# Output stage: the gathered part is added by an accumulating DMA between a ScalarE scale and a VectorE add

## What was changed

ScalarE scales the cosine product out of PSUM into `stage` at step 4. GpSimd then issues a DMA that adds the gathered part from DRAM to that buffer; the issue stands in GpSimd's order behind the gather nine steps on. VectorE adds only the sine product, at step 10 in place of 8. The two products with -1/D that give minus the mean go from VectorE to ScalarE. The plain load of the gathered part is gone, and TensorE waits for the two banks of a tile apart. The later steps of a tile move from 10, 11, 13, 14, 16 to 12, 13, 15, 16, 17. New semaphores (`o_cosine`, `o_added1`, `o_mean1`, `o_mean2`) are declared as the others are.

```diff
--- before.py
+++ after.py
@@ -203,7 +203,7 @@
         v_stored = [sem(f"v_stored{n}") for n in range(3)]
         mv_loaded = [sem(f"mv_loaded{n}") for n in range(2)]
         ox_loaded = [sem(f"ox_loaded{n}") for n in range(2)]
-        oc_loaded = [sem(f"oc_loaded{n}") for n in range(4)]
+        oc_added = [sem(f"oc_added{n}") for n in range(4)]
         o_stored = [sem(f"o_stored{n}") for n in range(4)]
 
         block = ctx.enter_context(nc.Block())
@@ -370,10 +370,6 @@
             sp.dma_start(bias[:, 1, :], row(beta)).then_inc(s["rows_bias_loaded"], 16)
 
             def out_loads(n, r):
-
-                sp.wait_ge(o_stored[n % 4], n // 4 * 16)
-                sp.wait_ge(s["combined_stored"], n * 16 + 16)
-                sp.dma_start(stage[:, 2 + n % 4, :], dram_rows(combined, n, P)).then_inc(oc_loaded[n % 4], 16)
 
                 sp.wait_ge(s["o_stats2"], freed(n, 2))
                 sp.dma_start(stage[0:r, n % 2, :], dram_rows(x, n, r)).then_inc(ox_loaded[n % 2], 16)
@@ -434,6 +430,15 @@
                     .then_inc(s["chunk_indexed"], 1)
                 return surplus
 
+            def add_combined(step):
+                i, at_step = step // PER_TILE, step % PER_TILE
+                for n, j, at in in_flight(at_step, i, OUT_STEPS, 6) if step >= 0 else ():
+                    if at == 5:
+                        pool.wait_ge(s["o_added1"], done(n))
+                        pool.wait_ge(s["combined_stored"], n * 16 + 16)
+                        pool.dma_start(stage[:, 2 + n % 4, :], dram_rows(combined, n, P), accum_op=ALU.add)\
+                            .then_inc(oc_added[n % 4], 16)
+
             def gather_tile(seq, surplus):
                 at = seq % 2 * PER_TILE
                 pool.wait_ge(s["chunk_indexed"], done(seq))
@@ -447,6 +452,8 @@
                         out=plain(row_ring[k % RING]), out_offset=None, in_=table,
                         in_offset=bass.IndirectOffsetOnAxis(ap=index_slots[:, at + k:at + k + 1], axis=0)
                     ).then_inc(landed[k % RING], 16)
+                    if seq >= OUT_SEQ:
+                        add_combined((seq - OUT_SEQ) * PER_TILE + k - RING)
                 with pool.If(surplus > 0):
                     first, end = surplus_range(pool, seq)
                     with pool.Fori(first + PER_TILE, end) as c:
@@ -465,12 +472,14 @@
             surplus = lay_out(0)
             for seq in range(0, TILES):
                 surplus = gather_tile(seq, surplus)
+            for step in range(OUT_LOOPS * PER_TILE - RING, (OUT_LOOPS + 1) * PER_TILE):
+                add_combined(step)
 
 
         @block.scalar
         def _(act):
             for name in ("g_x_hi", "g_kept", "chunk_rounded", "q_rect", "q_root",
-                         "q_kept", "m_hi", "o_hi", "o_root1", "o_root2", "o_scaled2"):
+                         "q_kept", "m_hi", "o_hi", "o_root1", "o_root2", "o_scaled2", "o_added1", "o_mean1", "o_mean2"):
                 act.sem_inc(s[name], LEAD)
             extras_done = act.alloc_register("act_extras")
             act.reg_mov(extras_done, 0)
@@ -630,9 +639,18 @@
                 act.wait_ge(s["o_products"], freed(n, 2))
                 act.copy(operands[:, 2 * slot, :], turned_banks[slot][:, :]).then_inc(s["o_hi"], 1)
 
+            def o_scale(n):
+                act.wait_ge(s["o_cosine"], done(n))
+                act.wait_ge(s["o_norm_ready"], done(n))
+                act.wait_ge(o_stored[n % 4], n // 4 * 16)
+                act.activation(stage[:, 2 + n % 4, :], banks[3 + 2 * (n % 2)][:, :], ACT.Copy,
+                               scale=stats[:, 4 + n % 2, 4:5]).then_inc(s["o_added1"], 1)
+
             def o_root(n, j, which):
                 st = stats[:, j, :]
                 act.wait_ge(s[f"o_stats{which}"], done(n))
+                act.activation(st[:, 1:2], st[:, 0:1], ACT.Copy, scale=-1.0 / D).then_inc(s[f"o_mean{which}"], 1)
+                act.wait_ge(s[f"o_mean{which}"], done(n))
                 act.activation(operands[:, 5 + n % 2, :], stage[:, 2 + j, :], ACT.Square, bias=st[:, 1:2],
                                accum_out=st[:, 2:3]).then_inc(s[f"o_squared{which}"], 1)
                 act.wait_ge(s[f"o_squared{which}"], n + 1)
@@ -658,11 +676,13 @@
                     for n, j, at in in_flight(k, i, OUT_STEPS, 6):
                         if at == 3 and not after_last(n + 1):
                             o_round(n + 1, (n + 1) % 2)
-                        if at == 10:
+                        if at == 4:
+                            o_scale(n)
+                        if at == 12:
                             o_root(n, n % 4, 1)
-                        if at == 13:
+                        if at == 15:
                             o_root(n, n % 4, 2)
-                        if at == 16:
+                        if at == 17:
                             o_last(n, n % 4, TAIL if after_last(n + 1) else P)
                 if i < OUT_LOOPS:
                     extra_chunks(i + OUT_SEQ, surplus)
@@ -1028,34 +1048,23 @@
                 link(dve.reciprocal(st[:, 7:8], st[:, 6:7]))
                 dve.tensor_scalar(st[:, 4:6], pair, st[:, 7:8], None, ALU.mult).then_inc(s["o_norm_ready"], 1)
 
-            def less_mean(link, j, total):
-
-                link(total)
-                return dve.tensor_scalar(stats[:, j, 1:2], stats[:, j, 0:1], -1.0 / D, None, ALU.mult)
-
             def o_mix(n, j):
                 z, slot = stage[:, 2 + j, :], n % 2
-                link = linked("mix_linked", n, 2)
                 dve.wait_ge(s["o_products"], done(n))
-                dve.wait_ge(s["o_norm_ready"], done(n))
-                dve.wait_ge(oc_loaded[j], n // 4 * 16 + 16)
-                link(dve.scalar_tensor_tensor(z, banks[3 + 2 * slot][:, :], stats[:, 4 + slot, 4:5], z,
-                                              ALU.mult, ALU.add))
-                total = dve.scalar_tensor_tensor(z, banks[4 + 2 * slot][:, :], stats[:, 4 + slot, 5:6], z,
-                                                 ALU.mult, ALU.add, accum_out=stats[:, j, 0:1])
-                less_mean(link, j, total).then_inc(s["o_stats1"], 1)
+                dve.wait_ge(oc_added[j], n // 4 * 16 + 16)
+                dve.scalar_tensor_tensor(z, banks[4 + 2 * slot][:, :], stats[:, 4 + slot, 5:6], z,
+                                         ALU.mult, ALU.add, accum_out=stats[:, j, 0:1]).then_inc(s["o_stats1"], 1)
 
             def o_affine(n, j):
                 z, st = stage[:, 2 + j, :], stats[:, j, :]
-                link = linked("affine_linked", n, 4)
+                link = linked("affine_linked", n, 3)
                 dve.wait_ge(s["o_root1"], done(n))
                 link(dve.reciprocal(st[:, 3:4], st[:, 2:3]))
                 link(dve.scalar_tensor_tensor(z, z, st[:, 1:2], bias[:, 0, :], ALU.add, ALU.mult))
                 link(dve.scalar_tensor_tensor(z, z, st[:, 3:4], bias[:, 1, :], ALU.mult, ALU.add))
                 dve.wait_ge(ox_loaded[n % 2], n // 2 * 16 + 16)
-                total = dve.scalar_tensor_tensor(z, z, 0.0, stage[:, n % 2, :], ALU.max, ALU.add,
-                                                 accum_out=st[:, 0:1])
-                less_mean(link, j, total).then_inc(s["o_stats2"], 1)
+                dve.scalar_tensor_tensor(z, z, 0.0, stage[:, n % 2, :], ALU.max, ALU.add,
+                                         accum_out=st[:, 0:1]).then_inc(s["o_stats2"], 1)
 
             def o_factors(n, j):
                 st = stats[:, j, :]
@@ -1079,11 +1088,11 @@
                             o_split(n + 1, (n + 1) % 2)
                         if at == 3:
                             o_norm(n, n % 2)
-                        if at == 8:
+                        if at == 10:
                             o_mix(n, n % 4)
-                        if at == 11:
+                        if at == 13:
                             o_affine(n, n % 4)
-                        if at == 14:
+                        if at == 16:
                             o_factors(n, n % 4)
                 if summing:
                     extra_chunks(i + OUT_SEQ, surplus)
@@ -1099,7 +1108,7 @@
         @block.tensor
         def _(pe):
             for name in ("g_x_turned", "g_summed", "bins_used", "chunk_summed", "gcn_summed", 
-                         "v_summed", "q_summed", "m_summed", "o_turned", "o_normed", "o_products"):
+                         "v_summed", "q_summed", "m_summed", "o_turned", "o_normed", "o_cosine", "o_products"):
                 pe.sem_inc(s[name], LEAD)
             pe.sem_inc(s["extra_summed"], LEAD)
             extras_done = pe.alloc_register("pe_extras")
@@ -1353,12 +1362,15 @@
                                 o_turn(n + 1, (n + 1) % 2)
                             pe.wait_ge(s["o_split"], done(n))
 
-                            pe.wait_ge(s["o_stats1"], freed(n, 2))
+                            pe.wait_ge(s["o_added1"], freed(n, 2))
                             o_norms(n, slot)
```

(9 more changed lines are left out.)

## What the kernel has to compute

```python
# x: (6250, 512); 106,250 edges (src, dst), sorted by dst
Q = relu(x @ Wq + bq);  V = x @ Wv + bv
Q = relu(layer_norm(Q)); H = pi / (2 m) * sum(Q, 1)**2          # m = 2 (max - min) of sum(Q, 1)**2
cosQ, sinQ = Q * cos(H), Q * sin(H)
out  = cosQ @ (cosQ.T @ V) + sinQ @ (sinQ.T @ V)
norm = cosQ @ cosQ.sum(0) + sinQ @ sinQ.sum(0) + eps
gcn  = segment_sum((x @ Wg)[src] * dinv[src] * dinv[dst], dst) + bg
z = relu(layer_norm(out / norm + gcn + V, gamma, beta))
result = layer_norm(x + z)
```

## The kernel as it stood

| | before |
|---|---|
| time, median of 3 (lowest to highest) | 1853.28 us (1850.29 to 1859.52) |
| profiled execution: its own time | 1844.56 us |
| profiled execution: its span | 1842.7 us |
| TensorE matmuls busy | 1622.2 us, 88% |
| VectorE busy | 1579.1 us, 86% |
| ScalarE busy | 959.5 us, 52% |
| GpSimd busy | 1023.2 us, 56% |
| chain that ended last | PE 43%, DVE 43%, issue 5%, DMA 3%, ACT 2%, POOL 2% |

### Its profile

One profiled execution on the slowest core, in us unless ns is written; L12 is line 12 of the kernel. 1 busy time (PEld: TensorE's weight loads), 2 busy tenths in 40 slices (PEclk: granted clock), 3 DMA queues, 4 the chain that ended last, 5 costly groups with the idle time before them and its releaser, 6 DMA issues.

```text
span 1842.7 us, 26402 instructions
## 1 busy us (share of the span) xinstructions
PE 1622.2 (88%) x7707; PEld 1236.5 (67%) x7707; DVE 1579.1 (86%) x4322; ACT 959.5 (52%) x1789; POOL 1023.2 (56%) x1008
## 2 busy tenths in 40 slices
PE   5888983899999999699999999997999989899895
PEld 4556661677777777377777777765777666677664
DVE  7999993888888888788887988877899989989896
ACT  2222212555555555466665666655566656566564
POOL 0000004677777777577776678874566556566560
PEclk9999995899999999799999899998899989999898
DMA  6445568788888888678887688876677767777673
GB/s 224 155 165 173 178 240 295 248 294 292 280 290 281 288 286 300 204 236 254 254 264 228 202 252 258 265 240 192 200 238 228 243 206 223 224 232 227 205 244 90
DMA packets 179592, 433.09 MB, mean 235 GB/s; under 512 B 24558, under 2 KB 26218, under 8 KB 179432
## 3 DMA queue, kind: packets, MB, share of 16 engines
q0 software_dynamic: 71120, 233.10, 41.8%
q1 hardware_dynamic: 87180, 159.65, 25.9%
q10 hardware_dynamic: 21132, 38.50, 5.5%
HBM read 354.13 MB, written 77.03 MB: 234 GB/s over the span
## 4 chain that ended last, share of the span: by engine, by line
PE 43%; DVE 43%; issue 5%; DMA 3%; ACT 2%; POOL 2%; SPq 1%; DVEq 1%; POOLq 0%; ACTq 0%
PE bank L1111 9%; PE bank L1112 9%; PE bank L1113 8%; PE bank L1195 7%; DVE stage L794 7%; PE bank L1197 7%; DVE rows L839 5%; DVE split L839 5%; DVE one_hot L835 3%; DVE stage L790 3%; DVE stage L1053 2%; DVE stage L1056 2%; DVE stage L1044 2%; DVE stage L1042 2%; DVE operands L803 1%
## 5 line engine op out<-in xcount | busy, mean ns | idle before, releaser
L446 POOL DMA_INDIRECT split<-scaled_g,index_slots x490 | 546.6, 1115 | 319.9 <-PE bank L1197 203.0
L446 POOL DMA_INDIRECT rows<-scaled_g,index_slots x392 | 437.9, 1117 | 156.9 <-issue 95.5
L525 ACT CAST split<-split 128x512 fp32r<-128x512 f32 x490 | 302.3, 620 | 347.5 <-PE bank L1197 187.1
L1195 PE MATMUL bank<-split,one_hot 128*128 128x512 f32 x882 | 377.1, 428 | 106.3 <-DVE split L839 51.3
L839 DVE TENSOR_TENSOR split<-split 128x512 fp32r<-128x512 f32 x490 | 337.6, 689 | 52.0 <-ACT split L525 26.6
L525 ACT CAST split<-rows 128x512 fp32r<-128x512 f32 x392 | 240.4, 618 | 162.8 <-PE bank L1197 115.2
L1111 PE MATMUL bank<-weights,operands 128*128 128x512 f32 x784 | 320.5, 409 | 4.2 <-DMA operands<-turned_x 4.2
L1195 PEld LDWEIGHTS bank<-split,one_hot 128*128 128x128 f32 x882 | 168.9, 191 | 227.7 <-issue 82.2
L835 DVE TENSOR_SCALAR one_hot<-node_id,dst_slots 128x128 fp32r<-128x128 f32 x882 | 253.2, 287 | 76.6 <-PE bank L1197 42.4
L1112 PE MATMUL bank<-weights,operands 128*128 128x512 f32 x784 | 313.2, 400 | 0.0
L1113 PE MATMUL bank<-weights,operands 128*128 128x512 f32 x784 | 312.7, 399 | 0.0
(11 more groups left out here) (201 smaller groups left out, 2508.4 us busy)
## 6 DMA issues: line engine op xcount, KB each, us to landing
turned_x<-operands SPq DMA_DIRECT2D x49, 512.0 KB, 3.0
operands<-turned_x SPq DMA_DIRECT2D x49, 512.0 KB
stage<-values SPq DMA_DIRECT2D x98, 256.0 KB
stage<-in_x SPq DMA_DIRECT2D x96, 256.0 KB, 2.6
scaled_g<-nodes SPq DMA_DIRECT2D x49, 256.0 KB, 3.6
own_rows<-scaled_g SPq DMA_DIRECT2D x49, 256.0 KB
values<-stage ACTq DMA_DIRECT2D x49, 256.0 KB
combine<-values SPq DMA_DIRECT2D x49, 256.0 KB
```

What stands on the lines that cost most here:

```text
L446: pool.indirect_dma_start(out=plain(row_ring[k % RING]), out_offset=None, in_=table, in_offset=bass.IndirectOffsetOnAxis(ap=index_slots[:, ...
L525: act.copy(hi_ring[k % SPLIT], plain(row_ring[k % RING])).then_inc(s["chunk_rounded"], 1)
L1195: pe.matmul(gcn_banks[seq % 2][:, :], one_hot[:, slot, :], hi_ring[slot], start=k == 0, stop=False, skip_group_check=True)
```

## Expected

The prediction took VectorE and TensorE to bound the output stage, with TensorE capping the gain: a tile falls from 11.6 to about 11.0 us, 0.6 us x 49 = 30 us, so 1853 - 30 = 1823 us, range 1796 to 1862 us.

## Measured

The edit cost 0.94% of the run time.

The change made the kernel slower: 1871.35 us (median of 6, 1867.4 to 1875.49) against 1854.14 us for the kernel before (median of 6), a ratio of 1.0094 with a 95% interval of 1.0067 to 1.012. The profiled execution took 1874.06 us, with a span of 1872.2 us.

A forecast was written before the change was run, and what follows sets the result against it.

The forecast's parts named there:

- What VectorE gives up: Output stage: each tile's VectorE work loses one 128x512 pass (0.748 us) and two small products, together 1.06 us, 52 us over 49 tiles.
- TensorE lets a tile fall to about 11.0 us: Output stage: TensorE caps the gain; a tile took 11.1 us at full clock and was expected to fall from 11.6 us.
- At 60% it has room: Output stage: ScalarE, busy about 60%, can take a scale of about 0.582 us and two small instructions per tile.
- The strongest way to the other side: Output stage: accumulating DMA 2 us late per tile, tile grows 0.9 us net, kernel 1898 us; slower by over 0.5%: 0.19.

## Review

### Why the prediction was wrong

The kernel was forecast at 1823 us, faster by 30 us, in a range of 1796 to 1862 us; it took 1871.35 us. The main cause: the change moves the later steps of every output tile by two (the last one by one), and there they meet the steps of the neighbour tiles in another order. With the same moved work, but the later steps six steps after their old places, the ratio was 0.9828 in place of 1.0094. One meeting could be shown by itself: an older tile's second square and root now stand ahead of the next tile's rounding in ScalarE's order, at the same step. ScalarE runs in order and is tied to VectorE by three buffers for rounded chunks, so VectorE, relieved of work, waited for ScalarE's roundings: 70 us in 550 us of the output stage, against 11 before. With those two pieces of ScalarE work exchanged, and nothing else, the loss went (ratio 0.9985). That is 1.1 of the 2.7 points; the rest lies in the other places.

- What VectorE gives up was forecast at 1.06 us a tile, 52 us in all. This nearly held: its busy time fell from 1579.1 to 1534.0 us, 45 us.
- That TensorE lets a tile fall to about 11.0 us was forecast. It can fall to 10.71 us: with the later steps six steps after their old places, where they meet the other tiles' steps as they did before, the same moved work took 1815.88 us against 1849.6 (ratio 0.9828). TensorE was then busy for 99% of a stretch at full clock, and for 96% of the three behind it. The forecast gain of 1.6% was there to be had, in another order.
- "At 60% it has room", said of ScalarE, is the step that failed. The share was right (63 to 65% after) and the conclusion was not: room on average is not room in the steps where the work was put, and VectorE's waits for ScalarE's roundings, put at nothing, came to 70 us. At ScalarE's 68 to 73% in the best order there was no loss. The scale and the minus mean go in beside the square and root of an older tile, the rounding of the next tile and the final scale.
- The new steps were not priced at all. In the kernel before, with both products left on VectorE, they alone gave a ratio of 1.0137, as much as the whole change. There the final scale waited 56 us for factors that were made one step ahead in place of two, and the same two pieces met at step 3; how that loss divides between the two wasn't tried.
- The strongest way to the other side was an accumulating DMA that lands late. In the kernel after, where the sine addition stands at step 10, VectorE waited 0.5 us for it in 550 us. With the DMA, and so the gathered part, left out, the kernel still was slower (ratio 1.0115). The DMA does bear on it indirectly: with the old steps VectorE waited 98 us for it and the ratio was 1.0461, so this form of the change cannot keep the old steps. Part of that is the place of the issue, which came 3.7 us or more after the end of ScalarE's scale in most tiles.
- ScalarE's waits for VectorE misled as well. The kernel after has 35 us of ScalarE waiting for the norm factors ahead of its scale; with the scale one step later that wait went and the kernel got slower (ratio 1.0198), since the wait passed on to the final scale, 51 us. With the exchange the wait stayed (36 us), and the loss went all the same.

The Trainium skill, in "PSUM — Partial Sum Buffer", section "Engine vs sequencer instructions", says that the queues of ScalarE, VectorE and GpSimd are strictly first in, first out. The trace agrees: ScalarE stood idle for 0.83 us before its scale at 1560.93 us and rounded the next chunk only behind it, at 1561.52 us, though that chunk's gather had been issued at 1546.86 us and the last matmul of the chunk that held its buffer before had started at 1558.72 us.

What stays open: the place of the steps was tried in a few forms, and their best order was not sought. With the exchange VectorE still waited 40 us for the chunks' rounding, and 30 us under "issue" before the same line, so the rest of the gain lies in the other places, but which one holds it wasn't tried apart.

### What to carry to other kernels

When engines run interleaved tiles in program order, write down for each engine what falls on each step, with the other tiles' steps added in, before moving work or steps; an engine at 60% can be full in the three steps that matter. Where a new transfer needs a later step, shift by a whole period (here six steps, one tile), so that the steps meet as before, and price the shift by itself. A wait of an engine off the bound is a cost only if somebody waits for that engine: read who waits for it too.

### What the runs showed of the hardware

The accumulating DMA of 256 KB took longer than the plain transfers of 256 KB for which the profile has a landing, 2.6 to 3.6 us after their issue. With the old steps, where VectorE waited for it, one was issued at 1555.93 us, and VectorE's sine addition began at 1561.10 us, 5.2 us later; over the 49 tiles the median is 5.3 us (4.2 to 6.8). GpSimd:

```profile
1555.93 1.01 POOL L439 DMA_DIRECT2D stage<-gcn_plus_values  x1
```

VectorE:

```profile
1561.10 0.75 DVE L1055 SCALAR_TENSOR_TENSOR stage<-bank,stats,stage 128x512 f32<-128x512 f32 x1 [2.34 <-DMA stage<-gcn_plus_values]
```

The Trainium skill, in "DMA: Bandwidth & Descriptors", section "Anatomy of one DMA — SWDGE (gpsimd) path", fits a GpSimd-issued DMA with 2.0 us and bytes / 436e3; by that, an estimate, 256 KB takes 2.6 us, so the measured 5.3 us in a busy queue is about twice it, and the measurement decides. The same page, in "SWDGE vs HWDGE vs iDMA", says that an accumulating DMA can be issued from GpSimd alone; here it was, and its 1.015 us beside the gathers cost nothing that could be measured.

It also used more of the DMA engines. The queues in 1300 to 1800 us, first before, then after (packets, MB, share of 16 engines):

```profile
q0 software_dynamic: 20831, 68.30, 47.2%
q1 hardware_dynamic: 16546, 30.14, 19.1%
```

```profile
q0 software_dynamic: 25725, 75.73, 59.1%
q1 hardware_dynamic: 9792, 17.83, 10.5%
```

An estimate from these rows: before, q0 carried 261 gathers, 0.181% each; after, 249 gathers at that rate are 45.0%, which leaves 14.1% for some 41 accumulating transfers, or 0.34% each. On q1 12.3 MB less took 8.6% less, or 0.18% for 256 KB. By this estimate an accumulated byte took about 1.9 times the engine time of a loaded one.
